# Four column groups, a new order of stages, and gathers without products between them

## What was changed

- Products with 32 output rows (the weighted values, the mix of the samples, the third tap sum) go to different groups of 32 columns of the array: four groups of 256 or 128 columns of data, or two. The group sums of the attention read 64 rows at two row positions, and the two halves of `mixed` lie at different rows, in a free part of `E`.
- `ORDER` is another list; the scans, depthwise taps, blends and ratios are stages of their own ("sweep", "depth", "blend", "ratio"). The input has two buffers, and the second load of each image is gone.
- Many semaphores are raised once per stage and not once per instruction.
- GpSimd issues gathers only. VectorE computes the fourth corner. Before tiles 1 to 7 of an image GpSimd waits for a named place in TensorE's program (`gate`), except near the last images.

```diff
-    ("split_x", 0, 0, 1), ("attend", 2, 0, 1), ("conv2", 1, 5, 2), ("attend", 2, 1, 1), ("conv2", 1, 7, 1),
...
+    ("weigh", 2, 6, 1), ("blend", 4, 4, 1), ("mix", 4, 0, 1), ("conv2", 1, 0, 2), ("blend", 4, 5, 1), ("weigh", 2, 7, 1),
...
+    ("conv2", 1, 8, 7), ("mean", 2, 0, 1), ("conv2", 1, 15, 1), ("sample", 4, 6, 1), ("variance", 2, 0, 1),
+    ("conv2", 1, 16, 2), ("corners", 3, 0, 1), ("sample", 4, 7, 1), ("residual", 1, 0, 1), ("project", 2, 0, 1),
+    ("keys", 0, 0, 1), ("mix", 4, 1, 1), ("keys", 0, 1, 4), ("deform", 4, 0, 1), ("keys", 0, 5, 2), ("deform", 4, 1, 1),
...
         bnt = sb("bnt", [128, 3])
-        xin = sb("xin", [128, N])
+        xin = sb("xin", [128, 2, N])
-        xres = sb("xres", [128, N])
+        def pairs(buf, bank):
+
+            if len(buf.shape) == 2:
+                return buf[:].rearrange("p (h k t) -> p h k t", h=2, k=2)[:, :, bank, :]
+            return buf[:].rearrange("p (h k t) n -> p h k t n", h=2, k=2)[:, :, bank, :, :]
+            def gate(b, t):
+                last = b + 1 if t == 1 else b + 2
+                if t == 0 or last >= B:
+                    return
+                name, value = {1: ("us_ps", b + 2), 2: ("c2_ps", 2 * b + 6), 3: ("tap_ps", 3 * b + 7), 4: ("f_ps", 3 * b + 8),
+                               5: ("f_ps", 3 * b + 9), 6: ("s_ps", T * (b + 2) + 5), 7: ("st_ps", 2 * T * (b + 2) + 2)}[t]
+                pool.wait_ge(S[name], value)
+
             def indices(b, _):
                 wait(pool, "table_in", 16 * b + 16)
                 wait(pool, "ix_sb", b + 1)
-                wait(pool, "wq_sb", 3 * b + 3)
                 for t in range(T):
+                    gate(b, t)
                     wait(pool, "sm_sb", T * (b - 1) + t + 1)
                     for k in range(NT):
-                        m = nc.gpsimd.tensor_tensor(wq[b % 2][:, t, k, 3:4], ay[b % 2][:, 1, t, k:k + 1],
-                                                    wt1[b % 2][:, t, 2 * k + 1:2 * k + 2], ALU.mult)
-                        if k == NT - 1:
-                            m.then_inc(S["wq3_sb"], 1)
                         pool.indirect_dma_start(G[:, t, k, :], None, tables[b % 2], bass.IndirectOffsetOnAxis(
                             ap=ix[b % 2][:, NT * t + k:NT * t + k + 1], axis=0)).then_inc(gathered[t], 16)
 
                 for half in range(2):
-                    m = mm(ps[0:m_out, half * HALF:(half + 1) * HALF], w("sel")[0:96, 0:m_out],
+                    c0 = 32 * half if n == 2 else 0
+                    m = mm(ps[c0:c0 + m_out, half * HALF:(half + 1) * HALF], w("sel")[0:96, 0:m_out],
                            Y[0:96, i, HR * half:HR * half + HR, :], start=True, stop=True)
                 m.then_inc(S["f_ps"], 1)
             def weigh(b, j):
                 def values(j):
-                    for half in range(2):
-                        wait(pe, "e_sb", 2 * (T * b + j) + half + 1)
-                        group = 32 * ((j + 2 * half) % 4)
-                        m = mm(PC[group:group + 32, half * HALF:(half + 1) * HALF], f1T[:, j, :],
-                               rows(E[:, j % 2, :], half), start=j < 4, stop=j >= 4)
-                    m.then_inc(S["pv_ps"], 1)
+                    wait(pe, "e_sb", 2 * (T * b + j) + 2)
+                    for q in range(4):
+                        group = 64 * (q % 2) + 32 * ((j + q // 2) % 2)
+                        s = slice(q * QUARTER, (q + 1) * QUARTER)
+                        m = mm(PC[group:group + 32, s], f1T[:, j, :], E[:, j % 2, s], start=j < 2, stop=j >= T - 2)
+                    if j == T - 1:
+                        m.then_inc(S["pv_ps"], 1)
                 if part == 0:
                     wait(pe, "U_sb", b + 1)
                     for t in range(T):
-                        m = mm(PA[:, t * 32:(t + 1) * 32], U[:, 128 * t:128 * (t + 1)], w("gsum"), start=True, stop=True)
+                        bank = t // 2 % 2
+                        s = slice(64 * bank, 64 * bank + 64)
+                        c0 = HALF * bank + 64 * (t // 4) + 32 * (t % 2)
+                        m = mm(PA[:, c0:c0 + 32], U[s, 128 * t:128 * (t + 1)], w("gsum")[s, :], start=True, stop=True)
                     m.then_inc(S["us_ps"], 1)
...
                 if part == 2:
+                    wait(pe, "mixed_sb", b + 1)
                     for half in range(2):
-                        wait(pe, "mixed_sb", 2 * b + half + 1)
-                        mm(rows(PA, half), w("coT")[96:128, :], rows(mixed, half), start=True, stop=True).then_inc(S["co_ps"], 1)
+                        s = MIXED[half]
+                        m = mm(rows(PA, half), w("coT")[s, :], rows(E[s, 1, :], half), start=True, stop=True)
+                    m.then_inc(S["co_ps"], 1)
             def mix(b, half):
                 wait(pe, "sT_sb", T * b + 4 * half + 4)
                 for g in range(3):
-                    m = mm(PS[0:CB, :], w("w2T")[0:96, g * CB:(g + 1) * CB], sT[:, g, :], start=g == 0, stop=g == 2)
+                    for q in range(4):
+                        m = mm(PS[CB * q:CB * q + CB, 0:128], w("w2T")[0:96, g * CB:(g + 1) * CB], sT[:, g, 128 * q:128 * q + 128],
+                               start=g == 0, stop=g == 2)
                 m.then_inc(S["dcn_ps"], 1)
...
                 if part == 1:
+                    wait(act, "mix_ps", b + 1)
                     for half in range(2):
-                        wait(act, "mix_ps", 2 * b + half + 1)
-                        a_(rows(mixed, half), PC[0:32, half * HALF:(half + 1) * HALF], ACT.Copy).then_inc(S["mixed_sb"], 1)
+                        m = a_(rows(E[MIXED[half], 1, :], half), rows(PC[0:32, :], half), ACT.Copy)
+                    m.then_inc(S["mixed_sb"], 1)
...
             def corners(b, _):
-                wait(dve, "wq_sb", 3 * b + 3)
-                for g in range(3):
-                    wx = (wt0, wt1[b % 2])[g % 2]
-                    v.tensor_tensor(wq[b % 2][:, :, :, g], ay[b % 2][:, g // 2], wx[:, :, 1:18:2], ALU.mult)\
-                        .then_inc(S["corner_sb"], 1)
-
-            def sample(b, t):
+                wait(dve, "wq_sb", 2 * b + 2)
+                for g in range(4):
+                    wx = (wt0, wt1)[g % 2]
+                    m = v.tensor_tensor(wq[b % 2][:, :, :, g], ay[:, g // 2], wx[:, :, 1:18:2], ALU.mult)
+                m.then_inc(S["corner_sb"], 1)
+
+            def blend(b, t):
                 if t == 0:
-                    wait(dve, "corner_sb", 3 * b + 3)
-                wait(dve, "wq3_sb", T * b + t + 1)
+                    wait(dve, "corner_sb", b + 1)
                 dve.wait_ge(gathered[t], 144 * b + 144)
                 Gt = G[:, t].rearrange("p k (g c) -> p k g c", g=4)
                 v.tensor_tensor(Gt, Gt, wq[b % 2][:, t].unsqueeze(3).to_broadcast([128, 9, 4, CB]), ALU.mult).then_inc(S["gw_sb"], 1)
```

More of the change, by code:

```diff
@@ L15 @@
 HALF = N // 2
+QUARTER = N // 4
 HR = H // 2
@@ L59 @@
[L59 to L63, removed]
@@ L69 @@
-    ("offset", 2, 1, 1), ("sample", 3, 1, 1), ("weigh", 1, 1, 2), ("quads", 2, 0, 1), ("sample", 3, 2, 1)]
+    ("conv1", 1, 9, 3), ("maxrow", 2, 0, 1), ("blend", 4, 2, 1), ("offset", 3, 0, 1), ("blend", 4, 3, 1),
+    ("conv1", 1, 12, 1), ("weigh", 2, 0, 1), ("conv1", 1, 13, 1), ("offset", 3, 1, 1), ("conv1", 1, 14, 1),
+    ("weigh", 2, 1, 1), ("quads", 3, 0, 1), ("weigh", 2, 2, 1), ("quads", 3, 1, 1), ("weigh", 2, 3, 1),
+    ("quads", 3, 2, 1), ("sample", 4, 2, 1), ("weigh", 2, 4, 1), ("sample", 4, 3, 1), ("conv1", 1, 15, 1),
@@ new lines @@
+    ("conv2", 1, 16, 2), ("corners", 3, 0, 1), ("sample", 4, 7, 1), ("residual", 1, 0, 1), ("project", 2, 0, 1),
+    ("keys", 0, 0, 1), ("mix", 4, 1, 1), ("keys", 0, 1, 4), ("deform", 4, 0, 1), ("keys", 0, 5, 2), ("deform", 4, 1, 1),
+    ("keys", 0, 7, 1), ("depth", 2, 0, 5), ("norms", 0, 0, 1), ("taps", 1, 0, 2), ("depth", 2, 5, 2),
+    ("keyvalue", 0, 0, 1), ("blend", 3, 0, 1), ("carry", 3, 0, 1), ("tapsum", 1, 0, 1), ("fold", 0, 0, 1),
+    ("depth", 2, 7, 2), ("tapsum", 1, 1, 1), ("fold", 0, 1, 1), ("taps", 1, 2, 1), ("blend", 3, 1, 1),
@@ L189, in build @@
         u0 = rr
-        wt1 = [sb(f"wt1{n}", [128, T, 18]) for n in range(2)]
+        wt1 = sb("wt1", [128, T, 18])
         wt0 = sb("wt0", [128, T, 18])
@@ L195, in build @@
         em = sb("em", [128, T, 9])
-        ay = [sb(f"ay{n}", [128, 2, T, 9]) for n in range(2)]
+        ay = sb("ay", [128, 2, T, 9])
         wq = [sb("wq", [128, T, 9, 4])[:], w("pwS").rearrange("p (t k g) -> p t k g", t=T, k=9)]
@@ L344, in fold @@
                     wait(pe, "kv_sb", b + 1)
-                    wait(pe, "ksum_sb", b + 1)
-                    mm(PD[:, 0:C], kv[:, 1:1 + C], w("rwT"), start=True, stop=True).then_inc(S["m2_ps"], 1)
+                    mm(PD[:, 0:C], kv[:, 1:1 + C], w("rwT"), start=True, stop=True)
                     wait(pe, "vsr_sb", b + 1)
@@ L357, in numerator @@
                     wait(pe, "m3l_sb", b + 1)
-                    wait(pe, "mb_sb", b + 1)
```

(135 more changed lines are left out.)

198 lines of the change are left out of this document (90 added, 108 removed).

## What the kernel has to compute

```python
def block0(x):                       # linear attention, two 3x3 convolutions
    q, k, v = qw@x + qb, kw@x + kb, vw@x + vb
    wv = attention(q/norm(q), k/norm(k), v)          # through kv = k v^T
    h = conv3x3(conv3x3(rw@wv + rb, c1w) + c1b, c2w) + c2b
    return h*x + x
def block1(x):                       # position attention over 1024 x 1024
    f1, f2, f3 = (dsconv(x, dilation=d) for d in (1, 3, 5))     # 16 channels each
    return x + conv1x1(f1 @ softmax(f2^T f3)^T)
def block2(x):                       # group norm, 2x2 mean, gated two-way scans, resize
    y = silu(depthwise3x3(w_in @ pool(norm(x))))
    return x + resize(w_out @ (0.5*(scan_rows(y) + scan_cols(y)) * sigmoid(gate)))
def block3(x):                       # deformable 3x3 convolution on 32 channels
    h = relu(bn(w1@x)); off = conv3x3(h, woff)
    s = bilinear(h, off[:18]) * sigmoid(off[18:])    # 9 taps per pixel, 4 corners each
    return relu(bn(w3 @ relu(bn(w2 . s))) + x)
```

## Baseline

| | before |
|---|---|
| median of 3 runs | 1184.57 us (1181.55 to 1190.09) |
| profiled execution | 1184.38 us, span 1182.6 us |
| PE busy | 880.2 us (74%), 3582 matmuls |
| DVE busy | 632.8 us (54%), 1269 instructions |
| ACT busy | 487.6 us (41%), 942 instructions |
| POOL busy | 789.8 us (67%), 1168 instructions |
| chain that ended last | PE 47%, POOL 24%, DVE 16%, issue 6%, ACT 4% |

### Profiler output for the unedited kernel

How to read it: one execution, slowest core, us unless ns; L and a number is a source line. 1 busy time by engine, 2 the same in 40 slices (tenths; PEclk the granted TensorE clock), 3 DMA queues, 4 the chain that set the end, 5 groups by cost and what they waited for, 6 DMA issues and landing times.

```text
span 1182.6 us, 11289 instructions
## 1 busy us (share of the span) xinstructions
PE 880.2 (74%) x3582; PEld 525.6 (44%) x3582; DVE 632.8 (54%) x1269; ACT 487.6 (41%) x942; POOL 789.8 (67%) x1168
## 2 busy tenths in 40 slices
PE   3688989889799969997999799969978744322203
PEld 3565555546455645555555455545534311100000
DVE  5225436625685678567755776676658454312121
ACT  4025326453545545553546364736365423101000
POOL 3000000028887888788978886888788889888882
PEclk9699999789799989996999699989986855555555
DMA  3010010014323252234223422432232332323321
GB/s 146 1 36 1 1 36 1 1 30 82 44 40 60 57 86 41 55 66 78 41 54 84 63 40 50 81 48 43 51 64 40 62 64 40 64 44 63 44 42 34
DMA packets 31403, 58.43 MB, mean 49 GB/s; under 512 B 9696, under 2 KB 18800, under 8 KB 31088
## 3 DMA queue, kind: packets, MB, share of 16 engines
q0 software_dynamic: 18432, 37.79, 22.1%
q1 hardware_dynamic: 12912, 19.92, 4.9%
HBM read 48.88 MB, written 8.79 MB: 49 GB/s over the span
## 4 chain that ended last, share of the span: by engine, by line
PE 47%; POOL 24%; DVE 16%; issue 6%; ACT 4%; DMA 1%; POOLq 0%; DVEq 0%; SPq 0%; ACTq 0%
PE PD L313 19%; POOL G L299 19%; PE PC L451 4%; POOL wt L295 4%; PE PS L554 2%; PE PA L462 2%; PE PA L411 2%; DVE work L985 2%; POOL wq L295 2%; PE PC L411 2%; DVE G L1080 2%; PE PD L369 1%; DVE kvt L865 1%; PE PA L435 1%; PE PC L435 1%
## 5 line engine op out<-in xcount | busy, mean ns | idle before, releaser
L299 POOL DMA_INDIRECT G<-quad_table,ix x288 | 304.9, 1059 | 43.8 <-issue 43.2
L299 POOL DMA_INDIRECT G<-quad_table_odd,ix x288 | 302.0, 1049 | 43.8 <-issue 41.7
L313 PE MATMUL PD<-attn,c 128*128 128x512 f32 x864 | 259.0, 443 | 6.9 <-DVE attn L881 5.3
L295 POOL TENSOR_TENSOR wq<-ay,wt 128x1 f32<-128x1 f32 x288 | 83.6, 290 | 263.5 <-DMA quad_table<-work 258.2
L313 PEld LDWEIGHTS PD<-attn,c 128*128 128x128 f32 x864 | 167.6, 203 | 88.1 <-issue 42.8
L548 PE MATMUL PS<-wt,sm 128*96 128x128 f32 x192 | 39.2, 322 | 143.2 <-DVE sm L1086 142.7
L739 ACT ACTIVATE sT<-PS 96x384 f32<-96x384 f32 x64 | 31.0, 485 | 198.6 <-PE PS L548 198.1
L295 POOL TENSOR_TENSOR wt<-ay,wt 128x1 f32<-128x1 f32 x288 | 87.8, 305 | 19.5 <-DMA quad_table_odd<-work 14.1
L548 PEld LDWEIGHTS PS<-wt,sm 128*96 128x96 f32 x192 | 23.2, 145 | 174.2 <-issue 169.2
L713 ACT ACTIVATE S<-PT,bnb,bns 32x512 f32<-32x512 f32 x64 | 49.5, 773 | 83.7 <-PE PT L512 82.5
L1080 DVE TENSOR_TENSOR G<-G,wt 128x1152 f32<-128x1152 f32 x32 | 43.4, 1355 | 75.7 <-DMA G<-quad_table_odd,ix 75.6
(11 more groups left out here) (219 smaller groups left out, 1529.0 us busy)
## 6 DMA issues: line engine op xcount, KB each, us to landing
G<-quad_table,ix POOLq DMA_INDIRECT x288, 3.4
G<-quad_table_odd,ix POOLq DMA_INDIRECT x288, 3.4
xin<-in_x SPq DMA_DIRECT2D x8, 512.0 KB
xres<-in_x SPq DMA_DIRECT2D x8, 512.0 KB, 5.1
out_x<-res SPq DMA_DIRECT2D x8, 512.0 KB, 3.6
quad_table<-work SPq DMA_DIRECT2D x4, 561.0 KB
quad_table_odd<-work SPq DMA_DIRECT2D x4, 561.0 KB
wt<-in_weights SPq DMA_DIRECT2D x1, 1334.0 KB, 6.5
```

Of the source, the lines that this page charges most:

```text
L295: m = nc.gpsimd.tensor_tensor(wq[b % 2][:, t, k, 3:4], ay[b % 2][:, 1, t, k:k + 1], wt1[b % 2][:, t, 2 * k + 1:2 * k + 2], ALU.mult)
L299: pool.indirect_dma_start(G[:, t, k, :], None, tables[b % 2], bass.IndirectOffsetOnAxis(ap=ix[b % 2][:, NT * t + k:NT * t + k + 1], axis=0 ...
L313: m = mm(out, lhsT(i), rhs(j), start=start and n == 0, stop=stop and n == 2)
```

## Forecast, written ahead of the run

TensorE's chain of waits (116.5 us per image) and GpSimd (about 108 us) bound the kernel. Image 7's reduction at about 845 us, then 60 to its table, 87 gathers, 15 output: 1,010 us; predicted 1,015, range 970 to 1,085 us.

## On the chip

Change in run time: -10.9%.

| | before | after |
|---|---|---|
| median | 1185.03 us (8 runs, 1181.55 to 1190.09) | 1056.34 us (8 runs, 1053.12 to 1059.62) |
| ratio | | 0.8914 [0.8893, 0.8935] |
| span of the profiled execution | 1182.6 us | 1053.4 us |

What follows compares the result with a forecast made beforehand.

Steps and rivals of the forecast that it cites:

- Its frame: Whole kernel: TensorE's round, 116.5 us, and GpSimd's about 108 us per image both bound it; without products TensorE sets the period.
- The term that was mis-sized most: End of the kernel: image 7's own chain from its attention reduction at about 845 us to its table takes some 60 us.
- The second term: GpSimd's gathers without products: 72 per image at about 1.21 us each, about 87 us per image.
- The sizes inside the round: TensorE's period: 4 to 5 us less each for weighted values and mix, 2 us for smaller products; about 104 to 108 us.
- The forecast way to be slower: Gates opening late leave last tiles to the next round; TensorE waits for blends, period 120 us, total 1,200 us; slower 0.04.

## Afterwards

### Why the prediction was right

The time, 1056.34 us, lies in the range of 970 to 1,085 us, 41 us above the centre. Its frame held: two limits stood close together in the kernel before, TensorE's round and GpSimd's time per image, and the change moved both. Inside the frame several terms were off, and that their sum came this near is in part luck.

**The main cause is two changes that need each other: the new list of stages, and gathers without products on GpSimd.** With the list alone exchanged, in kernels without products or gates, the time went from 1133.85 to 1054.13 us, 80 us. With the products put back on GpSimd in the changed kernel it took 1148.08 us and not 1056.34, 92 us: GpSimd then needs 111 us per image without a pause, and TensorE's shorter round is worth little. In the old order, taking the products away gave only 39 us (1145.75 us), nearly all of it in the emptying, as TensorE's round of 115 us held the rest.

**What the list does.** In the old order TensorE stood still for 18.0 us of a 112.9 us round, mostly behind chains on VectorE: 5.3 us for the ratios before the turn, 2.4 us for blends that it needed at once, 2.1 us for the scans. The new list puts other TensorE work between such a chain and the stage that needs it. The waits for the ratios and the blends are gone, that for the scans is 0.7 us, and 9.4 us of idle time are left in 102.3 us. The waits also go with a lower clock. Windows of the kernel before, around the waits of one round:

```profile
525.00:536.00 11.00, 10.19 (x50) 6.82 (x50) 7.22 (x13) 8.40 (x15) 9.62 (x17) 1.00 0.69 184
536.00:547.00 11.00, 8.65 (x35) 5.54 (x33) 7.97 (x18) 4.09 (x6) 9.67 (x17) 0.71 0.48 57
547.00:556.00 9.00, 4.45 (x13) 2.57 (x13) 5.26 (x15) 3.58 (x7) 8.01 (x12) 0.50 0.35 44
556.00:562.00 6.00, 6.00 (x17) 4.26 (x16) 5.50 (x12) 0.40 (x1) 5.27 (x9) 0.58 0.26 48
562.00:573.00 11.00, 11.00 (x44) 7.95 (x43) 8.89 (x17) 5.01 (x7) 9.62 (x17) 1.00 0.33 46
```

The second number is the time that TensorE is busy, and the third number from the right is the granted clock: 1.00 (2.4 GHz) in the first stretch, 0.50 (1.2 GHz) where TensorE is busy for 4.45 of 9 us, still 0.58 in the next stretch although it is busy throughout, and 1.00 again after that. So products behind a wait ran at a lower clock too.

**The term that was mis-sized most: 60 us from image 7's attention reduction to its table.** The prediction put this reduction at 845 us, the table 60 us later, 87 us of gathers behind it and 15 us for the last tile and the output. In the kernel after, the reduction (PE) and the issue of the stores that bring the tables of images 6 and 7 to HBM (SPq; start us, us, engine):

```profile
849.34 1.96 PE PA L478 x16
```

```profile
833.97 0.28 SPq L274 DMA_DIRECT2D quad_table<-work  x1
...
924.91 0.28 SPq L274 DMA_DIRECT2D quad_table_odd<-work  x1
```

From the reduction to the issue of the store it took 75.6 us. The kernel before already had 78.4 us there, from 932.73 to 1011.13 us. Image 6's gathers began 7.0 us after its store was issued, at 841.0 us; so image 7's table was ready at about 932 us, an estimate, and not at 905. Its gathers began at 936.4 us, when GpSimd had finished image 6: the row of two images on GpSimd cost only some 4 us beyond the table's own chain. Both ways of adding up meet at the end: 849.3 + 87.1 + 96.7 + 20.3 us along image 7, or 841.0 + 192.1 + 20.3 us along GpSimd, 1,053.4 us. The prediction too had said that the two end at about the same place.

That the reduction came at 849 us and was forecast for 845 is luck. Image 6's came 24 us sooner than forecast, at 745.5 and not at 770, and image 7's followed it after 104 us and not after 75.

**The second term: a gather at 1.059 us plus a gap of 0.15 us, so 87 us per image without the products.** Between two gathers the gap is 0.30 us, and the changed kernel's last two images take 96 us each. The gap of 0.15 us had been read before a gather that follows a product, and behind a product the gap is half as long.

**The sizes inside the round were wrong and nearly cancelled.** The prediction gave most of the shorter round to the column groups, some 11 us of TensorE's work per image, and little to the order. The work did leave: the mix of the samples in the kernel after, by form,

```profile
L561 PE MATMUL PS<-sT,wt 96*32 96x128 f32 x384 | 17.6, 329 | 2.3 <-ACT sT L749 2.3
```

is busy for 17.6 us where one group took 55.8 us, and the weighted values for 44.0 where they took 70.9, factors of 3.2 and 1.6 (the values ran in two groups before). The Trainium skill, TensorEngine Tiling (Array Packing), section Theoretical Speedup, states up to 4 times for dimensions of 32 or less; both factors lie within that. But the round shrank by about 2 us in either order (115.0 to 113.3 us with the groups alone, 102.4 to 100.8 us in the new list), and the whole kernel by 17 us (1073.28 to 1056.34 us). In one round of the new list the products that the groups touch shrank by 8.8 us. Of these, 2.7 us became idle time, 4.8 us went to other products that ran longer (twelve tap products took 5.11 us at a granted clock of 0.53, and 3.13 us at 1.00 without the groups), and 1.3 us left the round. The expectation from work alone, rounds of 111 to 113 us without the groups, was wrong in the same way.

**The forecast way to be slower did not come.** Gates that open late were to stretch the round to 120 us. GpSimd waited for TensorE for 21 us in all, and without the gates the kernel took 1054.13 us, the same.

Not told apart here: what the fewer raises and the second input buffer gave by themselves. They stayed in the kernel with the old list, whose rounds (113.3 us on average) are those of the kernel before with the groups alone, so little of the round can be theirs.

### What to carry to other kernels

Where two engines are each nearly full, measure what each needs per round and expect little from relieving one: here gathers without products gave 39 us alone, all the rest of the change 37 us without them, and both together 129 us. On an engine that runs its list in order, idle time is a matter of the list: look for chains on another engine that it waits for at once, and put its own other work between them and the stage that needs them. Work that is taken from such an engine shows in the time only as far as its next wait does not come sooner and its clock does not fall: here 8.8 us of work per round were worth 1.3 us. For the end of a kernel, read the last item's own chain from the trace before: here it had 78 us from the last reduction to the store of the last table, where 60 were put into the sum.

### What the runs showed of the hardware that was not expected

- A gather that follows a gather starts 0.30 us after the one before has ended (170.4 us over 559 waits); one that follows a small product on the same engine starts 0.15 us after it (84.9 us over 558). So taking a product of 0.29 us away saved about 0.18 us per gather. The Trainium skill, DMA: Bandwidth & Descriptors, section Anatomy of one DMA — SWDGE (gpsimd) path, lists the generation of descriptors as "small, variable" within a fixed cost of about 2.0 us per transfer. In this trace a gather of 128 rows holds GpSimd for 1.015 us on average, which is not small here; what part of it is descriptors, the trace doesn't say. A long row of gathers is bounded by GpSimd here and not by the transfers: in the late stretch of the kernel after the gathers follow each other at the gap of 0.30 us, and the 16 DMA engines are busy for 0.32 of the time.
- Waits came with a lower clock: in the 112.9 us round of the old list the mean granted clock was 0.91, in the 102.3 us round of the new one 0.95, and the 108 products of the 3 x 3 convolutions in a round took 443 and 418 ns each on average (old list and new list, with the same instructions).
